# Attention plus expert layer on one core: VectorE's attention program without a loop, maxima and exponentials by head

**Trace summary.** How to read it: one execution, slowest core, us unless ns; L and a number is a source line. 1 busy time by engine, 2 the same in 40 slices (tenths; PEclk the granted TensorE clock), 3 DMA queues, 4 the chain that set the end, 5 groups by cost and what they waited for, 6 DMA issues and landing times. The chain is left out here.

```text
span 1942.8 us, 51673 instructions
## 1 busy us (share of the span) xinstructions
PE 1716.7 (88%) x16578; PEld 1442.6 (74%) x16594; DVE 1441.6 (74%) x5246; ACT 1153.0 (59%) x3347; POOL 938.2 (48%) x1255
## 2 busy tenths in 40 slices
PE   5898988988989889889889898479999999999997
PEld 4677776777777777767767776368888888888886
DVE  5778767767767767767677675577888888888885
ACT  3677666666666767666666676136554545455452
POOL 3666655656556555556555565133343333334322
PEclk9999999999999999999999999689999999999999
DMA  5223222222222222222222221000000001000001
GB/s 173 68 71 76 72 61 70 68 63 68 72 61 71 67 63 68 68 66 68 67 66 68 62 74 42 28 12 18 18 19 18 18 19 27 25 18 18 18 13 22
DMA packets 104731, 100.29 MB, mean 52 GB/s; under 512 B 20705, under 2 KB 70754, under 8 KB 104290
## 3 DMA queue, kind: packets, MB, share of 16 engines
q1 hardware_dynamic: 103680, 96.79, 19.6%
q10 hardware_dynamic: 866, 1.26, 0.2%
HBM read 22.47 MB, written 8.39 MB: 16 GB/s over the span
## 5 line engine op out<-in xcount | busy, mean ns | idle before, releaser
L296 POOL TENSOR_TENSOR qk<-turned_ab,swapped_b 128x512 f32<-128x512 f32 x256 | 326.9, 1277 | 476.2 <-DMA swapped_b<-turned_ab 392.7
L375 ACT ACTIVATE probs<-scores,neg_max 128x128 f32<-128x128 f32 (+1 forms) x1024 | 422.9, 425 | 206.3 <-DVE neg_max L493 206.3
L493 DVE CUSTOM_DVE_ANT_0 scores<-scores,mask_sb 128x256 f32<-128x256 f32 (+1 forms) x1024 | 329.9, 392 | 129.1 <-issue 102.7
L482 DVE SCALAR_TENSOR_TENSOR turned_ab<-qk_p,bqk_sb,turn_sb 128x512 f32<-128x512 f32 x512 | 360.6, 746 | 73.7 <-PE qk_p L597 67.1
L645 PE MATMUL turned_p<-ident,probs 128*128 128x128 f32 x1536 | 229.5, 289 | 111.7 <-ACT heads_T L365 99.4
L645 PEld LDWEIGHTS turned_p<-ident,probs 128*128 128x128 f32 x1536 | 182.9, 148 | 164.4 <-issue 106.3
L359 ACT ACTIVATE probs_T<-turned_p 128x768 f32<-128x768 f32 x256 | 208.0, 813 | 162.8 <-PE turned_p L645 162.7
L597 PE MATMUL qk_p<-x_hl,w_hl 128*128 128x256 f32 x1536 | 263.1, 309 | 29.6 <-DVE turned_ab L482 24.2
L597 PEld LDWEIGHTS qk_p<-x_hl,w_hl 128*128 128x128 f32 x1536 | 208.9, 199 | 78.7 <-DVE turned_ab L482 52.1
L1208 PEld LDWEIGHTS down<-w_sb,mid 128*128 128x128 f32 x2048 | 247.2, 192 | 11.8 <-ACT mid L972 1.6
L1208 PE MATMUL down<-w_sb,mid 128*128 128x128 f32 x2048 | 249.3, 275 | 1.2 <-DVE acc L1054 1.2
(11 more groups left out here) (116 smaller groups left out, 2711.1 us busy)
## 6 DMA issues: line engine op xcount, KB each, us to landing
swapped_b<-turned_ab SPq DMA_DIRECT2D x1024, 64.0 KB, 2.0
x_in<-in_x SPq DMA_DIRECT2D x32, 128.0 KB, 2.2
x_res<-in_x SPq DMA_DIRECT2D x32, 128.0 KB, 2.3
x<-x_new SPq DMA_DIRECT2D x32, 128.0 KB, 1.9
xb<-x SPq DMA_DIRECT2D x16, 256.0 KB, 3.2
xr<-x SPq DMA_DIRECT2D x16, 256.0 KB, 3.0
out<-fin SPq DMA_DIRECT2D x64, 64.0 KB, 1.9
w_sb<-in_w SPq DMA_DIRECT2D x2, 1024.0 KB, 8.3
```

The lines of the kernel that those rows point to most:

```text
L296: pool.tensor_tensor(qk[row.parity][:, side, 2 * j:2 * j + 2, :], turned_ab[n % 4][:, 0, :, :], swapped_b[n % 4][:, :, :], ALU.add).then_i ...
L375: last = act.activation(probs[u % 4][:, h, at:at + keys], scores[u % 2][:, h, at:at + keys], ACT.Exp, scale=-1.0, bias=neg_max[u % 4][:, t ...
L482: last = dve.scalar_tensor_tensor(out=turned_ab[n % 4][:, :, c, :], in0=part, scalar=bqk_sb[:, col:col + 1], in1=turn_sb[:, side, :, :], o ...
L493: last = dve.tensor_tensor_reduce(s, s, mask_sb[:, COLS - keys:COLS], -1.0, 3.0e38, ALU.add, ALU.min, neg_max[u % 4][:, t, h:h + 1])
```

**Timings so far.**

- time, median of 3 runs: 1944.39 us (1942.16 to 1946.12)
- profiled execution: time, span: 1944.56 us, 1942.8 us
- PE, PEld busy: 1716.7 us (88%), 1442.6 us (74%)
- DVE, ACT, POOL busy: 1441.6 us (74%), 1153.0 us (59%), 938.2 us (48%)

**Reference program.**

```python
proj = x @ W_in.T + b_in
q, k, v = ...                      # 16 heads of 64
q = _rope(q, sin, cos); k = _rope(k, sin, cos)
att = jnp.einsum('bhqd,bhkd->bhqk', q, k) * scale
att = jnp.where(mask, att, -inf)   # causal
att = softmax(att)
y = jnp.einsum('bhqk,bhkd->bhqd', att, v)
out = y.reshape(b, t, H * VD) @ W_out.T + b_out
...
x = x + _layernorm(_L0_attn_ref(_layernorm(x), ...))
x = x + _layernorm(_L0_ffn_ref(_layernorm(x), ...))
```

**Modification.** VectorE's rows are written out, without a loop; the small memsets that carried a wait in the loop ("spacer") go. The four pieces of a pair's maxima run head by head, and the semaphore tells ScalarE after each head, so that its exponentials of a head wait for that head alone. ScalarE's order in a step becomes: even pair's head 0, head 1, copies of heads, odd pair's head 0, copy of the side job, odd pair's head 1, copy of the odd pair's turned probabilities; before, that last copy stood ahead of three of the odd pair's four pieces. VectorE inverts the odd pair's sums ahead of the normalisation of a new row. The loops of the four other engines stay.

```diff
--- before.py
+++ after.py
@@ -120,8 +120,6 @@
         mask_sb = sb("mask_sb", [128, COLS])
         ones_row = sb("ones_row", [1, 128])
         eps_col = sb("eps_col", [128, 1])
-        spacer = sb("spacer", [128, 1])
-        spacer_max = sb("spacer_max", [128, 4])
 
         x_in = [sb(f"x_in{i}", [128, TILES, D]) for i in range(2)]
         x_res = [sb(f"x_res{i}", [128, TILES, D]) for i in range(2)]
@@ -364,17 +362,14 @@
                 wait(act, out_ready, (row + -2).count(2, 2))
                 act.activation(heads_T[row.parity][:, u, :], heads_p[u % 2], ACT.Copy).then_inc(heads_done, 1)
 
-            def exponentials(row, u, pieces):
-
-                act.wait_ge(max_done, row.count(PAIRS, u + 1))
+            def exponentials(row, u, h):
+
+                act.wait_ge(max_done, row.count(2 * PAIRS, 2 * u + h + 1))
                 wait(act, probsT_ready, row.count(PAIRS, u - 3))
                 for t, at, keys in BLOCKS:
-                    for h in range(2):
-                        if (t, h) not in pieces:
-                            continue
-                        last = act.activation(probs[u % 4][:, h, at:at + keys], scores[u % 2][:, h, at:at + keys], ACT.Exp, scale=-1.0,
-                                              bias=neg_max[u % 4][:, t, h:h + 1], accum_out=sums[u % 4][:, t, h:h + 1])
-                if (0, 1) in pieces:
+                    last = act.activation(probs[u % 4][:, h, at:at + keys], scores[u % 2][:, h, at:at + keys], ACT.Exp, scale=-1.0,
+                                          bias=neg_max[u % 4][:, t, h:h + 1], accum_out=sums[u % 4][:, t, h:h + 1])
+                if h == 1:
                     last.then_inc(exp_done, 1)
 
             act.wait_ge(eps_made, 1)
@@ -397,7 +392,6 @@
                         wait(act, v_ready, (new + -1).count(4, 0))
                         act.activation(x_hl[new.parity][:, HI, :], side_p[:, 0:COLS], ACT.Copy).then_inc(x_hi, 1)
 
-                LEAD, REST = ((1, 0),), ((1, 1), (0, 0), (0, 1))
                 for s in range(STEPS):
                     if b.exists():
                         copy_turned(b, 2 * s)
@@ -409,18 +403,19 @@
                         root(mv_in, ln_in, rstd_in, ln_root, new)
                     ahead, u = unit(b, 2 * s, 2)
                     if ahead.exists():
-                        exponentials(ahead, u, LEAD + REST)
+                        exponentials(ahead, u, 0)
+                        exponentials(ahead, u, 1)
                     for back in (-1, 0):
                         row, n = unit(b, 2 * s, back)
                         if row.exists():
                             copy_heads(row, n)
                     if ahead.exists():
-                        exponentials(ahead, u + 1, LEAD)
+                        exponentials(ahead, u + 1, 0)
                     empty_side(2 * s)
+                    if ahead.exists():
+                        exponentials(ahead, u + 1, 1)
                     if b.exists():
                         copy_turned(b, 2 * s + 1)
-                    if ahead.exists():
-                        exponentials(ahead, u + 1, REST)
                     empty_side(2 * s + 1)
                 if b.static and b.number() == -1:
                     copy_bias()
@@ -450,7 +445,7 @@
                 for t in range(TILES):
                     last = dve.bn_stats(stat_in[:, t, :], xs[:, t, :])
                 last.then_inc(ln_stat, 1)
-                wait_apart(dve, ln_stat, row.count(1, 1), spacer[:, :])
+                wait(dve, ln_stat, row.count(1, 1))
                 for t in range(TILES):
                     last = dve.bn_aggr(mv_in[:, t, :], stat_in[:, t, :])
                 last.then_inc(ln_step, 1)
@@ -486,13 +481,13 @@
             def maxima(row, u):
 
                 dve.wait_ge(scores_ready, row.count(PAIRS, u + 1))
-                wait_apart(dve, exp_done, row.count(PAIRS, u - 3), spacer_max[:, u % 4:u % 4 + 1])
-                for t, at, keys in BLOCKS:
-                    for h in range(2):
+                wait(dve, exp_done, row.count(PAIRS, u - 3))
+                for h in range(2):
+                    for t, at, keys in BLOCKS:
                         s = scores[u % 2][:, h, at:at + keys]
                         last = dve.tensor_tensor_reduce(s, s, mask_sb[:, COLS - keys:COLS], -1.0, 3.0e38, ALU.add, ALU.min,
                                                         neg_max[u % 4][:, t, h:h + 1])
-                last.then_inc(max_done, 1)
+                    last.then_inc(max_done, 1)
 
             def invert_sums(row, u):
 
@@ -513,7 +508,7 @@
                 for t in range(TILES):
                     last = dve.bn_stats(stat_out[:, t, :], att[:, t, :])
                 last.then_inc(out_step, 1)
-                wait_apart(dve, out_step, row.count(6, 3), spacer[:, :])
+                wait(dve, out_step, row.count(6, 3))
                 for t in range(TILES):
                     last = dve.bn_aggr(mv_out[:, t, :], stat_out[:, t, :])
                 last.then_inc(out_step, 1)
@@ -557,6 +552,8 @@
                         low_half_x(new)
                     if s == 3 and prev.exists():
                         finish(prev)
+                    if row.exists():
+                        invert_sums(row, u + 1)
                     if nxt.exists():
                         turn(nxt, 2 * s + 1)
                     if s == 0 and b.static and b.number() == -1:
@@ -564,12 +561,11 @@
                         wait_tables()
                     if s == 0 and new.exists():
                         normalise(new)
-                    if row.exists():
-                        invert_sums(row, u + 1)
                 if b.static and b.number() == -1:
                     add_out_bias()
 
-            steps(dve, step)
+            for number in range(-2, ROWS + 2):
+                step(Row(0, number))
 
         @block.tensor
         def _(pe):
```

**Outcome.** Change in run time: -5.2%.

The changed kernel takes 1842.25 us (1840.49 to 1845.42) against 1944.43 us: a ratio of 0.9477, with a 95% interval of 0.946 to 0.9494, 102 us less. The profiled execution has a span of 1843.6 us.

A forecast was written before the change was run, and what follows sets the result against it. The prediction took TensorE to set the pace, with gaps from VectorE's loop edge and from waits for copied heads. Its terms, 55 + 33 - 8 = 80 us saved, gave 1864 us, range 1838 to 1900 us.

The forecast's parts named there:

- VectorE's loop edges: VectorE's wait before a pass's first maxima: twelve edges of 5.4 us, 65 us, counted as 55 us gained.
- the earlier copies of heads: TensorE's odd turn waits less for copied heads: about 0.6 us in second steps, 0.45 in third, 33 us in 32 rows.
- a copy that comes later: In first and last steps, the odd pair's turned probabilities, copied behind three more pieces, can hold TensorE: 8 us off.
- The memsets are too small to count: The small memsets in VectorE's loop, removed by the change, were given no share of the forecast gain.
- A written-out program that stops for instructions in every row: Rival: VectorE stops 32 times instead of twelve, 20 times 5.4 us more, about 2050 us; chance of slower 0.04.

**Why the prediction was right, and where its sum was off.**

The prediction gave 1864 us with a range of 1838 to 1900 us; measured were 1842.25 us, so it held, at the low end. It had three terms: 55 us for VectorE's loop edges, 33 us for the earlier copies of heads, and 8 us taken off for a copy that comes later. That is 80 us, and 102 us came.

The main cause is the loop edge. In the kernel before, VectorE stopped at each of twelve returns of its loop for 2.7 us, and shortly after for 1.4 us more; ScalarE's exponentials, its copy of the heads and TensorE's next turn queued behind it. TensorE, idle for about 3.6 us, went on at a granted clock of 0.50, 1.2 GHz, for the rest of the step.

The stops are waits for instructions. With 64 small memsets put ahead of the loop and nothing else, both stops went, the instruction queue's packets fell from 96 to 56, and the kernel took 1883.8 us instead of 1945.7: 62 us, 5.2 us an edge. With 128 memsets the stops came back at the same operations, with 97 packets, and the kernel took 1946.5 us. So it is neither the branch nor the waits on registers, but where the loop lies against blocks of instructions. (The memsets write a tile of their own, which also moves later tiles in SBUF. That was not tried apart, but it would not explain why the instruction packets come and go with the stops.)

The Trainium skill says, in "Runtime: NRT & Kernel Launch", section "Instruction fetch mechanics", that a taken branch whose target is outside the two resident blocks forces a fetch before execution can go on. The trace agrees with the fetch: three packets lie around a return and its two stops. The same section gives 16 KiB, or 256 instructions, to a block. Here the measurement differs: a packet of that queue is 0.79 MB / 96 = 8.2 KB, and a shift of 128 instructions brings the stops back where 64 took them away, so the placing repeats with half of that. Nor did only two such packets stay resident: the written-out program fetched 27 packets in about 24 rows, so the two rows of the loop fill at least 2.25 packets, and the well-placed loop ran on with hardly a fetch (3 packets in 800 us).

The lengths of the four steps of a row, from scores to scores on TensorE, show where the rest came from (us, means of two rows that follow each other; "loop" is with the 64 memsets, so without stops at the edge):

| step of a row | loop, old order | loop, head by head | written out, old order | written out, head by head (the changed kernel) |
|---|---|---|---|---|
| first | 8.21 | 8.06 | 8.31 | 8.13 |
| second | 9.55 | 8.89 | 9.05 | 8.77 |
| third | 9.20 | 8.95 | 9.05 | 8.79 |
| last | 8.05 | 7.87 | 7.97 | 7.86 |
| row | 35.01 | 33.77 | 34.38 | 33.55 |
| kernel | 1883.8 | 1851.8 | 1869.0 | 1842.3 |

Point by point:

- *Twelve edges of 5.4 us, 65 us, counted as 55 because the other engines' edges might have been hidden.* The 65 were nearly right (62 measured) and the cut was wrong. With VectorE's stops gone and all loops kept, two rows took 70.01 us, 35.0 us a row, and a row without an edge had taken 34.95 us before: the other engines' edges cost next to nothing.
- *The memsets are too small to count.* They and the rest of the loop's form were a term that the sum left out. With free edges, the loop cost 1883.8 - 1869.0 = 15 us in its 26 rows with the old order, and 1851.8 - 1842.3 = 10 us head by head. With the old order most of it lies in the second step: there VectorE's first maxima started 1.41 us behind the start of TensorE's scores in the kernel before (in a row without an edge), and 0.97 us written out. How much of this is the memsets and how much the waits against registers was not told apart.
- *Exponentials start after two pieces instead of four; the second and third steps of a row give back 0.6 and 0.45 us, 33 us in all.* The mechanism was right: TensorE's total wait for copied heads between 200 and 1300 us went from 94.1 us before, and 43.3 us with the loop written out alone, to 4.8 us. With ScalarE told only after both heads again, the changed kernel took 1881.2 us, so the early release is worth 39 us in it. The size depends on the loop, because the written-out program shortens the same two steps: in the loop they became 0.66 and 0.25 us shorter head by head, about 29 us in 32 rows, and written out 0.28 and 0.26 us, about 17 us.
- *The later copy of the odd pair's turned probabilities holds TensorE in the first and last steps, 8 us off.* In the changed kernel this did not come: from 200 to 1300 us the view shows no wait of TensorE's turn for that copy, and the first and last steps are 0.18 and 0.11 us shorter than with the loop written out alone, about 9 us in 32 rows. It does come without the early release: the last step grew from 7.97 to between 8.31 and 8.48 us, and the kernel took 1881.2 - 1869.0 = 12 us more than with the loop written out alone. TensorE there has 11 waits of up to 0.3 us for the copy; how much of the 12 us is the copy, and how much the earlier inversion or the order of the pieces, was not tried.
- *The two together, 33 - 8 = 25 us.* Measured were 1869.0 - 1842.25 = 27 us. That these are so close is luck: about 17 us instead of 33 in two steps, and 9 us gained instead of 8 lost in the other two.
- *A written-out program that stops for instructions in every row, about 2050 us.* It did not come. The changed kernel's instruction queue had 61 packets, fewer than the loop's 96, and the trace shows no stop of VectorE without a releaser in the attention part.

From one run to the next the sum closes: 1945.7 to 1883.8 us (edge, 62), to 1869.0 us (loop form, 15), to 1842.25 us (head by head, 27). That is 103 us against the 1945.7 us of the runs beside the experiments, and 102 us against the 1944.43 us of the first comparison.

The parts do not add in any order. The head-by-head order alone, in the loop, gained 60 us, because the edge came cheaper with it: 34 us instead of 62, which the same kernel with the 64 memsets shows (1885.6 and 1851.8 us). Why it came cheaper stays open; the trace shows a first wait of 1.75 instead of 2.58 us. With the edge free, the order is worth 32 us in the loop and 27 written out, since both halves shorten the second step. Whoever had tested each half alone would have counted 77 + 60 = 137 us for 102.

**What to carry to other kernels.**

Where an engine stops at the return of a loop for two or three microseconds with nothing to wait for, and again at one fixed operation soon after, look at the packets of the instruction queues before judging the loop: shift the engine's program by some dozens of harmless instructions, and if the stop goes, it is the placing of the loop that costs. Here, writing the program out removed the loop's return, and the waits against registers with it; its instructions then came in time. And before an experiment with half of a change is read as the worth of that half, see whether the shift of its instructions has changed the loop's edge.

**What the runs showed of the hardware that was not expected.**

Sixty-four useless memsets made the kernel 62 us (3.1%) faster, and 128 of them made no difference (ratio 1.0005). With 64 memsets VectorE's loop ran with hardly any fetches at all: from 200 to 1000 us the instruction queue that changes with VectorE's program carried 3 packets, against 54 in the kernel before and 27 in the changed one. The views of the DMA queues for that stretch, in this order the kernel with 64 memsets, the kernel before and the changed kernel:

```profile
q14 instruction: 3, 0.02, 0.0%
```

```profile
q14 instruction: 54, 0.44, 0.2%
```

```profile
q14 instruction: 27, 0.22, 0.1%
```

The written-out program fetches steadily, 27 packets in about 24 rows, and the trace shows no wait of VectorE for them; the loop before fetched about five packets a pass (54 in 800 us, at 75 us a pass) and stopped twice.
